# Start of a block's attention phase in a four-layer graph network: finer waits, an early request for the exponential table, and a reordered first row

### Which function is being tuned?

```python
def _sparse_attention(x, src, dst, wq, bq, wk, bk, wv, bv, wo, bo):
    q = (x @ wq + bq).reshape(N, H, Dh) * Dh ** (-0.5)      # H = 4, Dh = 128
    k = (x @ wk + bk).reshape(N, H, Dh)
    v = (x @ wv + bv).reshape(N, H, Dh)
    scores = jnp.einsum('ehd,ehd->eh', q[src], k[dst])
    smax = jax.ops.segment_max(scores, src, num_segments=N)
    ex = jnp.exp(scores - smax[src])
    denom = jax.ops.segment_sum(ex, src, num_segments=N)
    attn = ex / denom[src]
    out = jax.ops.segment_sum(attn[:, :, None] * v[dst], src, num_segments=N)
    return out.reshape(N, D) @ wo + bo

for i in range(NUM_BLOCKS):                                 # 4 blocks
    y = _cond_layer_norm(x, cond, s1_w[i], s1_b[i], b1_w[i], b1_b[i])
    x = x + _sparse_attention(y, src, dst, wq[i], bq[i], wk[i], bk[i], wv[i], bv[i], wo[i], bo[i])
    y = _cond_layer_norm(x, cond, s2_w[i], s2_b[i], b2_w[i], b2_b[i])
    x = x + jax.nn.relu(y @ m_w1[i] + m_b1[i]) @ m_w2[i] + m_b2[i]
```

### What does the change do?

Of a block's first score matmuls, each of the three column cuts waits for its own projections, the second tile's scores wait for the value rows, and the last queries are awaited where tile 8 reads them (that wait stood there before). ScalarE runs a one-element exponential as the phase before ends. Its wait for the cleared buffers moves to the first high part, and the waits for the values' low parts go. VectorE reads the second tile's scores before the first row's mass. In the normalising steps ahead of an attention phase (`s >= AFTER`) `turned_low` comes after `finish` and before the residual rows and statistics.

```diff
@@ TensorE
                     elif i >= 2:
                         pe.wait_ge(scored, T - 1)
+                    elif i == 1 and h == 0:
+                        pe.wait_ge(v_copied, 10 * b + 10)
                     if i == TILES - 2:
                         pe.wait_ge(proj_low, 24 * b + 6 * h + 6)
                     for cut, (a, z) in enumerate(CUTS):
+                        if h == 0 and i == 0 and cut > 0:
+                            pe.wait_ge(proj_low, 24 * b + 3 + cut)
                         at = BANK * score_bank(h, i)
...
-                pe.wait_ge(proj_low, 24 * b + 6)
-                pe.wait_ge(v_copied, 10 * b + 10)
+                pe.wait_ge(proj_low, 24 * b + 3)
@@ ScalarE
                 between(b - 1)
-                act.wait_ge(v_low, 10 * b + 10)
+                nc.scalar.activation(fx.mass[0:1, 0, 0:1], fx.ones[0:1, 0:1], ACT.Exp).then_inc(exp_own, 1)
+                act.wait_ge(exp_own, b + 1)
                 act.wait_ge(x_spilled, 96 * b + 96)
...
                     act.wait_ge(inverted, 2 * T + 2)
+                    if h == 0 and i == 0:
+                        act.wait_ge(parts_clear, b + 2)
...
-                act.wait_ge(parts_clear, b + 2)
@@ VectorE
                 if norm_at(bp, s - 2):
                     finish(*norm_at(bp, s - 2))
+                if norm_at(bp, s - 3) and s >= AFTER:
+                    turned_low(*norm_at(bp, s - 3))
...
                     scale(*norm_at(bp, s - 1))
-                if norm_at(bp, s - 3):
+                if norm_at(bp, s - 3) and s < AFTER:
                     turned_low(*norm_at(bp, s - 3))
...
                 dve.wait_ge(x_spilled, 96 * b + 96)
-                dve.wait_ge(v_low, 10 * b + 10)
...
                         if i >= 1:
-                            row_mass(dve, i - 1, T - 1)
+                            if (h, i) != (0, 1):
+                                row_mass(dve, i - 1, T - 1)
...
                         row_scores(dve, psum[0:TILE, at:at + NODES], i, T, HDIM1 ** -0.5)
+                        if (h, i) == (0, 1):
+                            row_mass(dve, 0, T - 1)
                         if i >= 1:
                             low_part(h, i - 1)
```

More of the change, by code:

```diff
@@ L805, in second_layer @@
         exped = sem("exped")
+        exp_own = sem("exponential_table")
         inverted = sem("inverted")
```

### Where does the old version spend its time?

One profiled execution on the slowest core, in us unless ns is written; L12 is line 12 of the kernel. 1 busy time (PEld: TensorE's weight loads), 2 busy tenths in 40 slices (PEclk: granted clock), 3 DMA queues, 4 the chain that ended last, 5 costly groups with the idle time before them and its releaser, 6 DMA issues. The chain is left out here.

```text
span 2342.4 us, 39819 instructions
## 1 busy us (share of the span) xinstructions
PE 2089.7 (89%) x15006; PEld 1628.7 (70%) x15006; DVE 1568.9 (67%) x3095; ACT 955.4 (41%) x1442; POOL 655.5 (28%) x488
## 2 busy tenths in 40 slices
PE   5999979998899999899999899999798996888883
PEld 5999937787777888787788787788685554333331
DVE  6779754778664778664778664778645134799974
ACT  0222213666333666333666333666320032144442
POOL 0000025201553201553200544200340000188883
PEclk9999989999999999999999999999999997899997
DMA  2000041889611788711788611688854200000001
GB/s 73 24 26 33 35 140 54 140 142 158 130 52 44 127 143 155 144 48 47 127 142 146 155 42 54 114 148 144 182 143 100 54 11 22 0 1 1 1 0 44
DMA packets 488367, 195.82 MB, mean 84 GB/s; under 512 B 441289, under 2 KB 457673, under 8 KB 488181
## 3 DMA queue, kind: packets, MB, share of 16 engines
q1 hardware_dynamic: 488181, 193.31, 40.4%
HBM read 62.94 MB, written 25.45 MB: 38 GB/s over the span
## 5 line engine op out<-in xcount | busy, mean ns | idle before, releaser
L718 PE MATMUL psum<-turned_probability_parts,values_high 125*128 125x125 bf16 x1600 | 281.3, 222 | 50.6 <-DMA turned_probability_parts<-probability_parts 27.4
L918 DVE CUSTOM_DVE_ANT_0 probabilities<-psum,counts 125x1250 f32<-125x1250 f32 x160 | 233.6, 1460 | 130.9 <-PE psum L720 130.7
L1460 ACT ACTIVATE probabilities<-probabilities,row_peaks 125x1250 f32<-125x1250 f32 x160 | 214.6, 1341 | 178.8 <-DVE row_peaks L922 178.7
L720 PE MATMUL psum<-turned_probability_parts,values_low 125*128 125x125 bf16 x1600 | 280.3, 221 | 0.0
L719 PE MATMUL psum<-turned_probability_parts,values_high 125*128 125x125 bf16 x1600 | 280.2, 221 | 0.0
L1658 DVE SCALAR_TENSOR_TENSOR probability_parts<-probabilities,row_masses,probability_parts 125x1250 bf16<-125x1250 f32 x160 | 246.1, 1538 | 15.1 <-ACT probability_parts L1470 15.0
L1992 POOL TENSOR_TENSOR logs_and_shifts<-logs_by_source,target_shifts_spread 125x1250 f32<-125x1250 f32 x80 | 208.2, 2620 | 107.6 <-ACT target_shifts_spread L2127 68.2
L1470 ACT ACTIVATE probability_parts<-probabilities,row_masses 125x1250 bf16<-125x1250 f32 x160 | 214.0, 1338 | 47.3 <-DVE row_masses L930 33.6
L2233 PE MATMUL psum<-probabilities_turned,values_and_ones 125*65 125x512 f32 (+1 forms) x480 | 190.0, 540 | 23.5 <-ACT probabilities_turned L2144 13.1
L718 PEld LDWEIGHTS psum<-turned_probability_parts,values_high 125*128 125x128 bf16 x1600 | 158.9, 99 | 73.5 <-issue 70.7
L703 ACT ACTIVATE norm_std<-norm_moments,norm_eps 125x1 f32<-125x1 f32 x120 | 35.2, 294 | 312.6 <-DVE norm_moments L699 312.6
(11 more groups left out here) (326 smaller groups left out, 5075.4 us busy)
## 6 DMA issues: line engine op xcount, KB each, us to landing
weight_stage<-in_L_gnn_m_w SPq DMA_DIRECT2D x32, 256.0 KB, 2.9
block_inputs_kept<-nodes SPq DMA_DIRECT2D x8, 896.0 KB
counts_kept<-counts_by_target_rows SPq DMA_DIRECT2D x10, 625.0 KB, 3.1
logs_kept<-counts SPq DMA_DIRECT2D x1, 5468.8 KB
nodes<-block_inputs_kept SPq DMA_DIRECT2D x12, 448.0 KB
turned_probability_parts<-probability_parts SPq DMA_TRANSPOSE x320, 3.6
counts_by_target<-counts_kept SPq DMA_DIRECT2D x2, 2187.5 KB
logs_by_source<-logs_kept SPq DMA_DIRECT2D x1, 4375.0 KB
```

Of the source, the lines that this page charges most:

```text
L718: pe.matmul(out, lh, rh, start=first, stop=False, skip_group_check=True)
L720: return pe.matmul(out, ll, rh, start=False, stop=last, skip_group_check=True)
L918: dve.tensor_tensor_reduce(prob[0:TILE, T % 2, :], scores, fx.count_src[0:TILE, i, 0:NODES], scale, MASKED, ALU.add, ALU.max, p[:, 0:1]).t ...
L1460: nc.scalar.activation(prob[0:TILE, T % 2, :], prob[0:TILE, T % 2, :], ACT.Exp, bias=fx.peak[0:TILE, T % 2, 1:2], accum_out=fx.mass[0:TILE ...
```

### How long did it take before?

| what | value |
|---|---|
| time, median of 3 runs | 2342.88 us (2342.68 to 2343.8) |
| the profiled execution: its own time / span | 2344.22 us / 2342.4 us |
| TensorE matmul (PE) busy | 2089.7 us, 89% |
| VectorE (DVE) busy | 1568.9 us, 67% |
| ScalarE (ACT) busy | 955.4 us, 41% |
| GpSimd (POOL) busy | 655.5 us, 28% |
| mean granted TensorE clock | 0.957 |
| attention phases, first score pass on VectorE to last | 404.6 to 1661.0 us, four phases |
| transposes of probability parts | 320 issues, median 3.6 us from issue to landing |

### What happened to the run time?

The kernel now needs 1.3% less time.

The changed kernel takes 2314.81 us (median of 4 runs, 2309.84 to 2316.43), the kernel before 2343.34 us: a ratio of 0.9874, 95% interval 0.9857 to 0.9891: 28.5 us less by the medians, 29.5 by the ratio. Measured again beside the last experiments, it took 2312.35 us against 2343.71 us, ratio 0.9865 (0.9848 to 0.9882). The prediction had 2332.6 us and a range down to 2329.

What follows compares the result with a forecast made beforehand. TensorE was taken to bound most of the second layer, a serial chain the starts of the attention phases. Gains: 3 x 2.0 + 2.5 + 1.8 = 10.3 us, so about 2332.6 us, range 2329 to 2338.5 us.

Steps and rivals of the forecast that it cites:

- the move of a low part: Between blocks: turned rows' low part ahead of the statistics shortens TensorE's wait for conditioned rows, three times 0.6, 1.8 us.
- the starts of the attention phases: Start of the four attention phases: a shorter serial chain up to the first weighted product, 8.5 us less.
- its 2.1 us: Between blocks: the time TensorE was said to wait for conditioned rows, to be shortened by about 0.6 us.
- The way to the slower side: Half of 40 normalising steps: moved low part delays VectorE's residual rows 0.66 us each, 13.2 us, giving 2347.6; slower 0.04.
- 3 times 2.0 plus 2.5: Attention starts: 2.0 us less for each of three blocks, 2.5 us in the first, where clearing the parts moves.
- The first weighted product: Second block's start: would begin near 773.7 instead of 776.39, 2.7 us less.
- the wait's 1.1: Second block's start: TensorE's 1.1 us wait for the last queries' low part, which the change removes.
- the 0.3 us forecast: Attention start: the second score pass, moved ahead of the mass, ends just after the exponential, costing about 0.3 us.
- the 4.0 assumed: Second block: from the low part's end near 769.7, its transpose landing in 3.6 to 4.3 us, product near 773.7.
- a low clock after the new idle stretch: Before the first weighted product: TensorE idles some 3 us and may lose up to 1.6 us to the clock.
- The low clock that the forecast saw in the kernel before: Second block, after the 2.9 us idle stretch: clock 0.50, score matmuls every 0.43 us instead of 0.23, some 1.6 us lost.
- The table load: Attention start, second block: the change takes the 1.28 us table load off the serial chain.

### Why was the prediction wrong?

The prediction said 2332.6 us, with 2329 to 2338.5; the kernel took 2314.81 us against 2343.34 before. The direction was right, and the gain forecast, 10.3 us, was about a third of the gain measured. One term carries most of the miss of 17.8 us: the move of a low part was put at 1.8 us and measured 15.0, and the starts of the attention phases were put at 8.5 us and measured 13.1. (Gains in us here are worked out from the ratio to the kernel before, measured on the same chip.)

**The main cause.** Moving the low part of the turned rows ahead of the residual rows was worth 15.0 us (12 to 18), about half of the gain: the kernel before with this move alone took 2328.46 us against 2344.24 (ratio 0.9936). It broke a circular wait, one that resolves by itself but late. VectorE stood at the residual row, waiting for TensorE's first second-layer product, with the low part of the second normalisation's last tile behind it in its program; TensorE needed that low part directly after the product. It waited for it four times, 11.4 us in all, and behind the last and longest of these waits took 5.49 us at a mean clock of 0.69 for matmuls that now take 3.82 us at 1.00. With the move made in that one step per block only, the kernel took 2330.02 us (0.9937); with it made in all other steps, 2344.39 us (1.0004).

**The step that failed.** The prediction valued the move at three times 0.6 us, 1.8 us in all, by TensorE's wait for conditioned rows. That wait shrank from 15.2 to 14.5 us over the whole trace, which the time does not show. The forecast took the move's value from the first wait that it found behind the moved instruction, read from a stretch that begins at 690 us (and its 2.1 us was that of weight loads; the matmuls waited 1.0 us there). The wait that mattered lay at 676 us in the same stretch between attention phases, and its row, 11.4 us for `turned_low`, was in the list of waits for the whole trace. The way to the slower side, residual rows delayed by the low part in half of the normalising steps, did not occur: with the move in all steps but the one that matters the time was that of before, and in that one VectorE stood idle 4 to 5 us anyway.

**The start of the attention phases was right in mechanism and too small.** The forecast had 3 times 2.0 plus 2.5, 8.5 us. The changed kernel without the move of the low part took 2330.19 us against 2344.24, ratio 0.9944, 13.1 us less (10 to 16). In the trace of the changed kernel the second head of the four attention phases (head 1) began 2.2, 3.1, 2.3 and 3.1 us sooner behind the last projection, 10.8 us in all; where the other 2 us of the 13.1 lie stays open. Three steps in it:

- The first weighted product was expected 2.7 us sooner and came 3.8 us sooner in the second block (12.42 instead of 16.22 us after the last projection). The first score pass gained 1.5 us, not the wait's 1.1: the first score matmul began 0.11 us behind the last projection matmul instead of 1.38, and the nine matmuls took 0.2 us less. That needed VectorE's wait for the values' low parts to go too; with TensorE's finer waits alone the pass gained only 0.87 us. Another 0.4 us is the reordering, which did not lengthen the chain by the 0.3 us forecast, and 0.3 us is the way from the low part to the product, 3.7 us instead of the 4.0 assumed. At head 1 3.1 us of the 3.8 were left.
- The forecast took 0.7 us a block off its 2.7, since a low clock after the new idle stretch might cost up to 1.6. In the profiled run of the changed kernel it fell in the first and third block, to a mean of 0.79 over 8 us, and cost about 0.8 us in each; in the second and fourth it stayed at 1.00. In a second trace of the same kernel the blocks were the first and the fourth. The low clock that the forecast saw in the kernel before had cost nothing: with that stretch filled by ten more matmuls the clock stayed at 1.00 and the kernel took 2346.88 us against 2344.24.
- The table load was priced rightly: with the early table and the moved waits alone the kernel took 2339.43 us against 2347.06, a ratio of 0.997 and 7.0 us less, and the second score pass came 1.37 us earlier for a load of 1.28 us.

**The reordering gave nothing.** The second score pass ahead of the first mass, alone, made the kernel slower (2351.09 against 2347.06 us), and the changed kernel without it was as fast as with it (ratios 0.9876 and 0.9874). The forecast counted it as a cost of 0.3 us on the chain. The traces do not show that cost: in the second block the changed kernel had its first low part 0.1 us, its third score pass 0.25 us and its first weighted product 0.1 us earlier with the reordering than without. Alone it moved TensorE's idle stretch onto the first weighted product, with a clock of 0.63 to 0.72 over the 8 us behind it and head 1 up to 2.8 us later than before; the traces tie this loss to the clock, though no run filled that stretch. A reader who explained the gain by the title's last part would be mistaken.

**What was left on the table.** With the last query projection moved behind the second score tile the kernel took 2303.9 us, a ratio of 0.9829 to the kernel before; the changed kernel beside it had 0.9865.

### What carries over to other kernels?

Where engines run fixed programs, look for an instruction whose inputs are long ready and which stands behind a wait for the very engine that needs it next; the list of waits over the whole trace, sorted by what is waited for, found this one, and a window chosen around the expected gain did not. Value an idle stretch only after asking which chain ends last behind it: filling one that hid under a transfer gave nothing, and moving one onto the weighted products made the kernel slower. When TensorE waits on a serial start, move work that is read late into the wait, as the last query projection was.

### What did the runs show of the hardware that was not expected?

- A low TensorE clock may be free, or not. In the kernel before TensorE ran at 0.50 from 772 to 774 us, and with the clock held at 1.00 there head 1 began 51.06 us behind the last projection instead of 50.90. Where the clock stayed low longer, a mean of 0.62 from the third score pass to the first weighted product (first block of the kernel with only the low part moved), head 1 came 1.1 us later. Behind the first weighted product a mean of 0.79 over 8 us cost about 0.8 us and 0.63 to 0.72 some 1.8 us (the medians over 56 block starts). After the idle stretch of 3.84 us that ended at 1746.71 the loss was 1.7 us.
- Idle stretches of like length did not always bring the low clock: 2.9 us did in the second block of the kernel before. In the changed kernel 2.11 us before the first weighted product did in the third block and 2.22 us in the second did not, and another execution of it had 2.11 us in the third block without.
- VectorE did not pass over the blocked residual row to the ready low part behind it. The Trainium skill, page "PSUM — Partial Sum Buffer", section "Engine vs sequencer instructions", states it: "ScalarE/VectorE/GpSimdE queues are strict FIFO." The trace agrees: the low part began at 675.91 us, behind a residual row that had waited 4.92 us.
